# Gate's and up's LoRA by pairs of samples from a pre-split table, and new orders of work at two changes of stage

**Trace summary.** How to read it: one execution, slowest core, us unless ns; L and a number is a source line. 1 busy time by engine, 2 the same in 40 slices (tenths; PEclk the granted TensorE clock), 3 DMA queues, 4 the chain that set the end, 5 groups by cost and what they waited for, 6 DMA issues and landing times.

```text
span 745.1 us, 11097 instructions
## 1 busy us (share of the span) xinstructions
PE 713.5 (96%) x3762; PEld 611.7 (82%) x3762; DVE 583.8 (78%) x1008; ACT 289.7 (39%) x526; POOL 289.2 (39%) x537
## 2 busy tenths in 40 slices
PE   8789999999999999989899999999999999879997
PEld 8677788888888888868678888888888888669996
DVE  8868877888887888699898979797878795655553
ACT  3443423343334343334353333342424242335554
POOL 5936423242324232450337162525344331324541
PEclk9899999999999999999999999999999999989999
DMA  8485612121222121413723132222212142203432
GB/s 228 104 139 164 161 57 86 57 85 58 86 84 85 58 86 56 86 29 113 254 75 114 53 106 71 81 80 67 88 62 84 31 130 83 91 11 104 128 113 93
DMA packets 82024, 69.72 MB, mean 94 GB/s; under 512 B 43184, under 2 KB 65712, under 8 KB 81968
## 3 DMA queue, kind: packets, MB, share of 16 engines
q1 hardware_dynamic: 73328, 46.44, 21.5%
q0 software_dynamic: 8320, 22.56, 10.1%
q10 hardware_dynamic: 320, 0.02, 0.0%
HBM read 60.09 MB, written 8.91 MB: 93 GB/s over the span
## 4 chain that ended last, share of the span: by engine, by line
PE 81%; DVE 10%; issue 6%; ACT 2%; DMA 1%; POOL 0%; POOLq 0%; DVEq 0%; ACTq 0%
PE bank L1552 35%; PE bank L1673 21%; PE bank L1560 7%; PE bank L1683 4%; PE bank L1810 3%; PE bank L1816 3%; PE bank L1848 2%; PE bank L1789 1%; DVE XC L1040 1%; PE bank L1505 1%; DVE hid L1164 1%; PE bank L1529 1%; DVE hs L1170 1%; PE bank L1493 1%; DMA BR<-in_L_cond_Bu_dram,boffs 1%
## 5 line engine op out<-in xcount | busy, mean ns | idle before, releaser
L1552 PE MATMUL bank<-XC,WC 128*128 128x512 f32 x1344 | 333.3, 394 | 12.2 <-DVE XC L1040 4.6
L1552 PEld LDWEIGHTS bank<-XC,WC 128*128 128x128 f32 x1344 | 244.4, 189 | 60.8 <-issue 7.0
L1673 PE MATMUL bank<-hs,wds 128*128 128x512 f32 x768 | 190.6, 398 | 6.8 <-DVE wds L1123 4.1
L1673 PEld LDWEIGHTS bank<-hs,wds 128*128 128x128 f32 x768 | 145.2, 192 | 36.9 <-DVE wds L1123 4.5
L464 POOL DMA_INDIRECT BR<-in_L_cond_Bu_dram,boffs x64 | 72.5, 1132 | 253.0 <-DVE BL L1117 238.4
L464 POOL DMA_INDIRECT BR<-in_L_cond_Bg_dram,boffs x64 | 75.8, 1184 | 89.4 <-DVE BL L1117 73.6
L726 ACT ACTIVATE hs<-hid 128x512 fp32r<-128x512 f32 x64 | 40.3, 630 | 164.3 <-DVE hid L1164 109.1
L1181 DVE TENSOR_TENSOR XA<-bank,XA 128x512 f32<-128x512 f32 x128 | 86.4, 686 | 18.6 <-PE bank L1673 16.2
L720 ACT ACTIVATE hid<-hid 128x512 f32<-128x512 f32 x48 | 30.4, 633 | 152.6 <-DVE hid L1147 83.1
L1560 PEld LDWEIGHTS bank<-UT,BL 128*128 128x128 f32 x512 | 76.4, 189 | 9.6 <-issue 0.9
L1560 PE MATMUL bank<-UT,BL 128*128 128x256 f32 x512 | 81.7, 282 | 0.6 <-DVE BL L1117 0.4
(11 more groups left out here) (184 smaller groups left out, 874.7 us busy)
## 6 DMA issues: line engine op xcount, KB each, us to landing
RW<-in_L_cond_Wg_dram SPq DMA_DIRECT2D x16, 512.0 KB, 3.5
RW<-in_L_cond_Wu_dram SPq DMA_DIRECT2D x16, 512.0 KB, 3.5
RD<-in_L_cond_Wd_dram SPq DMA_DIRECT2D x16, 512.0 KB, 3.4
out_dram<-XB SPq DMA_DIRECT2D x16, 256.0 KB, 2.1
XB<-in_x_dram SPq DMA_DIRECT2D x8, 256.0 KB, 6.9
x1park<-XB SPq DMA_DIRECT2D x8, 256.0 KB, 5.0
x2park<-XA SPq DMA_DIRECT2D x8, 256.0 KB, 2.4
XA<-x1park SPq DMA_DIRECT2D x4, 512.0 KB, 6.9
```

Source lines behind the costliest of these rows:

```text
L1552: last = nc.tensor.matmul(psum[:, :], WC[:, t, left, a, k, :], XC[:, right, b, k, :], start=(first and k == 0 and n == 0), stop=(k == 1 an ...
L1673: last = nc.tensor.matmul(psD[j % 2][:, :], by_feature(wds[:, f, a, :])[:, j % KT, :], hs[:, f, b, j // KT * 512:(j // KT + 1) * 512], sta ...
```

**Old kernel.**

- median of 3 executions: 746.84 us (744.89 to 747.26)
- profiled execution: 746.99 us, span 745.1 us, mean granted TensorE clock 0.984
- TensorE busy: 713.5 us (96%), 3762 matmuls
- VectorE busy: 583.8 us (78%)
- ScalarE busy: 289.7 us (39%)
- GpSimd busy: 289.2 us (39%)
- line 1560, LoRA matmuls 128x256: 512, 81.7 us busy
- line 1117 VectorE / line 685 ScalarE, split of B: 64 each, 44.1 / 39.7 us
- line 464 GpSimd, gathers of B: 128, 148.3 us

**Computes.**

```python
B, T, D = 32, 64, 512        # x: (32, 64, 512); hidden 2048, 8 adapters, rank 16
def lora_linear(x, W, A, B, idx):              # layer 1
    base = einsum('bsd,df->bsf', x, W)
    return base + einsum('bsr,brf->bsf', einsum('bsd,bdr->bsr', x, A[idx]), B[idx])
x = x + (einsum('bct,bcd->bdt', x, w0[i7]) + bias[i7][:, :, None])   # layer 0
gate, up = lora_linear(x, Wg, Ag, Bg, i7), lora_linear(x, Wu, Au, Bu, i7)
x = x + lora_linear(silu(gate) * up, Wd, Ad, Bd, i7)                 # layer 1
x = x + (einsum('btd,od->bto', x, W2) + einsum('btr,bor->bto', xa, B2[i6]) * s[i6][:, None, None])  # xa = x A2[i6]
x = x + einsum('bct,bcd->bdt', x, w3[i198])                          # layer 3
```

**Change tried.** B of gate and up is loaded once a unit of the first half (256 columns of all 128 adapter rows), split once into a high and a low part, and stored to a table in DRAM with the high rows above the low rows. `gather_b` fetches from it, for a pair of samples, 96 rows (three blocks of 32: high, high and low rows of B, by the offsets) straight into BL, which now has three places of four pairs; there are 8 gathers for each projection and unit instead of 4, and no copy or subtraction behind them. `lora` issues four matmuls of 128 columns and 96 rows for each group, where there were four of 256 columns and 128 rows. `select` and `u_own` place and mask the rank activations by pairs to match (high, low, high), so one matmul gives three partial products and the product of the two low parts falls away. At the change of halves and ahead of the last stage the orders on VectorE, ScalarE and TensorE change; the tables of layer 2's B are made in unit 12 instead of unit 4.

```diff
...
+                def load_b(unit):
+
+                    if unit == 1:
+
+                        sp.wait_ge(s_l0, PAIRS)
+                    elif unit:
+                        sp.wait_ge(s_bl, unit)
+                    for w in range(2):
+                        sp.dma_start(b_raw[min(unit, 1)][:, w, :], b_rows[w][:, unit * QT:(unit + 1) * QT]).then_inc(s_bld, 16)
+
+                def store_b(unit):
+                    sp.wait_ge(s_bl, unit + 1)
+                    for w in range(2):
+                        sp.dma_start(btab[w][unit].rearrange("(a p) f -> p a f", a=2),
+                                     b_split[min(unit, 1)][:, :, w, :].bitcast(f32)).then_inc(s_bst, 16)
...
+                    if unit + 1 < UNITS:
+                        store_b(unit + 1)
+                    if unit + 2 < UNITS:
+                        load_b(unit + 2)
                     if unit + 2 < ALL:
...
-                def gather_b(b):
-                    unit, rows = b // 2, (bg_rows, bu_rows)[b % 2]
-                    if b:
-                        pool.wait_ge(s_bl, 2 * b)
+                def gather_b(b, half):
+
+                    unit = b // 2
                     h, i = unit // UNITS, unit % UNITS
-                    for q in range(HQ):
-                        at = HQ * h + q
+                    if half == 0 and h == 0 and b % 2 == 0:
+                        pool.wait_ge(s_bst, 32 * (unit + 1))
+                    if b == 0:
+                        if half == 0:
+                            pool.wait_ge(s_poffs, 1)
+                        else:
+
+                            pool.wait_ge(s_u, 1)
+                    elif half == 0:
+                        if b >= 2:
+                            pool.wait_ge(s_prod, 8 * (b - 2) + 8)
+                        if b == 2 * UNITS:
+                            pool.wait_ge(s_u, 3)
+                    else:
+                        pool.wait_ge(s_prod, 8 * (b - 1) + 7)
+                    place = b_place(b, half)
+                    for c in range(HP // 2):
+                        at = HP * h + HP // 2 * half + c
                         nc.gpsimd.indirect_dma_start(
-                            BR[:, q, :], None, rows,
-                            bass.IndirectOffsetOnAxis(boffs[:, at:at + 1].bitcast(u32), 0),
-                            element_offset=i * QT).then_inc(s_br[q // 2], 16)
+                            BL[0:PROWS, place, c, :].bitcast(f32), None, btab[b % 2][i],
+                            bass.IndirectOffsetOnAxis(poffs[0:PROWS, at:at + 1].bitcast(u32), 0)).then_inc(s_bin[place], 16)
 
                 def adapters(n, count):
                     values = nc.values_load_multi_w_load_instructions(idx[0:1, 0, n:n + count], [mybir.EngineType.Pool],
@@ -514,26 +569,22 @@
...
-                gather_b(0)
-                gather_b(1)
+                gather_b(0, 0)
                 for unit in range(ALL):
                     h, i = unit // UNITS, unit % UNITS
-                    if unit == 0:
-                        gather_b(2)
-                        select_ad(0, cols)
-                        gather_b(3)
-                        continue
+                    b = 2 * unit
+                    gather_b(b, 1)
+                    gather_b(b + 1, 0)
                     select_ad(unit, cols)
+                    gather_b(b + 1, 1)
                     if unit + 1 == ALL:
                         continue
-                    gather_b(2 * unit + 2)
                     if i == UNITS - 1:
                         cols = adapters(2 * HP, 8) + adapters(2 * HP + 8, 8)
                         for q in range(HQ):
                             select_a(1, q, cols)
...
-                def b_high(b, piece):
-                    act.wait_ge(s_br[piece], 32 * (b + 1))
-                    if b % (2 * UNITS) == 0:
-
-                        act.wait_ge(s_u, 2 * (b // (2 * UNITS)) + 1)
-                    else:
-                        act.wait_ge(s_prod, 8 * (b - 1) + 7 + piece)
-                    at = slice(2 * piece, 2 * piece + 2)
-                    nc.scalar.activation(BL[:, 0, at, :], BR[:, at, :], ACT.Copy).then_inc(s_bh, 1)
+                def b_high(unit):
+
+                    act.wait_ge(s_bld, 32 * (unit + 1))
+                    if unit == 0:
+                        act.wait_ge(s_l0, 1)
+                    else:
+
+                        act.wait_ge(s_l0, PAIRS)
+                        act.wait_ge(s_bst, 32 * unit)
+                    nc.scalar.activation(b_split[min(unit, 1)][:, 0, :, :], b_raw[min(unit, 1)], ACT.Copy).then_inc(s_bh, 1)
 
...
+                def pair_rows():
+
+                    link(nc.vector.tensor_tensor(pick2, idxf.rearrange("p (d n) -> p d n", n=2),
+                                                 own2[:, :].unsqueeze(1).to_broadcast([P, PAIRS, 2]), ALU.mult))
+                    link(nc.vector.tensor_reduce(bsum2, pick2, X, ALU.add))
+                    link(nc.vector.tensor_scalar(bsum2, bsum2, float(RANK), row_pf[:, 2:3], ALU.mult, ALU.add))
+                    nc.vector.tensor_copy(poffs[:, :], bsum2).then_inc(s_poffs, 1)
...
+
+                    if t == U:
+                        dve.wait_ge(s_wl[G], w + 1)
+                    elif w:
+                        dve.wait_ge(s_wl[U], w)
                     nc.vector.tensor_tensor(s1, a21, a22, ALU.add).then_inc(s_comb[t], 1)
...
-                def b_low(b, piece):
-                    dve.wait_ge(s_bh, 2 * b + piece + 1)
-                    at = slice(2 * piece, 2 * piece + 2)
-                    nc.vector.tensor_tensor(BL[:, 1, at, :], BR[:, at, :], BL[:, 0, at, :].bitcast(f32),
-                                            ALU.subtract).then_inc(s_bl, 1)
+                def b_low(unit):
+                    dve.wait_ge(s_bh, unit + 1)
+                    nc.vector.tensor_tensor(b_split[min(unit, 1)][:, 1, :, :], b_raw[min(unit, 1)],
+                                            b_split[min(unit, 1)][:, 0, :, :].bitcast(f32), ALU.subtract).then_inc(s_bl, 1)
 
...
-                        UT[:, j, t * 512:(t + 1) * 512].rearrange("p (q n t) -> p q n t", q=2, n=DS),
-                        u_bank(h, m)[:, :].rearrange("p (q n t) -> p q n t", q=2, n=DS),
-                        own[:, :].unsqueeze(1).unsqueeze(3).to_broadcast([P, 2, DS, POS]), ALU.mult).then_inc(s_um, 1)
+                        UT[0:PROWS, j, t * 512:(t + 1) * 512].rearrange("p (x n t) -> p x n t", x=HP // 2, n=2),
+                        u_bank(h, m)[0:PROWS, :].rearrange("p (x n t) -> p x n t", x=HP // 2, n=2),
+                        own2[0:PROWS, :].unsqueeze(1).unsqueeze(3).to_broadcast([PROWS, HP // 2, 2, POS]), ALU.mult).then_inc(s_um, 1)
...
-                    if unit:
+                    if i:
                         p_combine(unit)
                     sum_u2(n)
+                    if unit and i == 0:
+                        p_combine(unit)
                     if i:
                         wd_low(unit - 1)
                         hs_low(unit - 1, 0, 1, 4)
-                    b_low(2 * unit, 1)
                     raw_low(U, unit)
-                    if unit == 1:
+                    if unit in (1, UNITS):
 
                         sum_u3(n)
                         sum_half22(n, tmp[:, 3, :], 1)
                     sums_low(U, unit)
                     if i:
                         ad_low(unit - 1)
-                    if unit != 1:
+                    if unit not in (1, UNITS):
                         sum_u3(n)
                         sum_half22(n, tmp[:, 3, :], 1)
...
@@ -1349,18 +1413,19 @@
                     up_window(unit)
                     if unit == UNITS - 1:
                         n = 2 * unit + 1
-                        wd_low(unit)
+                        ad_low(unit)
                         sum_c12(n, tmp[:, 1, :])
+                        evict(unit, 0)
                         gated(unit, n, 1, 4, 4)
-                        ad_low(unit)
+                        evict(unit, 1)
                         hs_low(unit, 0, 1, 4)
-                        evict(unit, 0)
-                        evict(unit, 1)
                         a_low(1, 0)
                         a_low(1, 1)
-                        a_sum(1)
                         evict(unit, 2)
                         evict(unit, 3)
+                        xc_low(1, T3)
+                        a_sum(1)
+                        t1_sum(1)
                         xc_low(1, T2)
                         xc_low(1, B22)
                         a_low(1, 2)
@@ -1378,12 +1443,10 @@
                         evict(unit, 7)
                         u_own(1, 0)
                         u_own(1, 1)
-                        xc_low(1, T4)
                         u_own(1, 2)
                         u_own(1, 3)
+                        xc_low(1, T4)
                         ud_mask(0)
-                        b_low(2 * unit + 2, 0)
-                wd_low(ALL - 1)
 
```

(128 more changed lines are left out.)

91 lines of the change are left out of this document (51 added, 40 removed).

**Forecast.** TensorE sets the pace in the sixteen units (busy 236.1 of 240 us); 9 us from narrower matmuls plus 7 us from the orders, with the first unit cancelling, make 16 us: 731 us, 721 to 743 in 8 of 10 cases.

**Effect.** The edit saved 1.6% of the run time.

| | before | after |
|---|---|---|
| median of four executions | 746.27 us (744.89 to 747.26) | 734.63 us (733.62 to 734.75) |
| profiled execution, span | 746.99, 745.1 | 734.75, 732.8 |
| mean granted TensorE clock | 0.984 | 0.992 |

The ratio is 0.9842 (95% interval 0.9823 to 0.9862): 11.8 us less, by the interval 10.3 to 13.2. Ratios, and the gains in us given with them, are of mean times; the medians themselves differ by 11.6 us. A second set of executions of the changed kernel gave 733.67 us, ratio 0.9835 (0.981 to 0.9859).

A forecast was written before the change was run, and what follows sets the result against it.

The forecast's parts named there:

- The narrower matmuls: Gate and up LoRA: a group of four falls from 0.47 to 0.40 us; 128 groups save 9 us.
- The orders: Change of halves and ahead of the last stage: 7 us back of 11 us lost to idle TensorE and lower clock.
- The copies of B: Inside a unit, copies and subtractions of B leave ScalarE and VectorE, where they are off the path; no gain counted.
- The start: First unit: fewer waits and the new split of B on VectorE about cancel.
- strongest rival: LoRA matmuls of 128 columns take 0.15 us each, groups 0.59 us: 15 us lost against 7 saved, 755 us; slower 0.08.

**Why the prediction held, and which of its steps did not.**

The prediction was 731 us (721 to 743), faster. The kernel took 734.63, 11.8 us less than before where 16 were forecast. Direction and range were right; the terms were not. The main cause of the gain is that TensorE waits less for VectorE and keeps its clock behind fewer waits: 5.6 us by the new orders, 2.0 to 2.5 us by the lighter VectorE. The narrower matmuls, forecast as the largest term, gave about 3.

**The narrower matmuls: forecast 9 us, measured about 3.** The step was: a group of four LoRA matmuls falls from 0.47 to 0.40 us, 128 groups give 9 us. The group did fall to 0.40 us. What failed is that the group was priced by itself. The group of four with 128 columns that the forecast was taken from, 0.36 us in the old kernel's trace, had the same bill behind it: the six matmuls of 256 columns there have 0.96 us in the trace, the same six without such a group ahead of them 0.88. In the changed kernel the six products of 512 columns behind a LoRA group went from 1.39 to 1.43 us, since their weights had to be loaded behind 128 columns and not behind 256: the loads of such a group start 110 to 113 ns apart and the loads of LoRA groups in no trace less than 108, while the second matmul of nearly every group starts only about 60 ns behind the first. A whole unit of 8 groups gained 0.16 us (35.88 to 35.72), 0.02 us a group. With the columns of the old kernel's matmuls halved and nothing else, the time fell by 3.4 us (ratio 0.9954, 0.9931 to 0.9977). The other side was measured too: with two matmuls of 256 columns in place of four of 128, the same columns in all, the kernel took 710.23 us in a single execution, 24.4 less, and each matmul left out was worth 0.107 us in a unit without a stall and 0.095 over the whole. At this size TensorE pays for the number of matmuls with a load each, not for their columns.

The Trainium skill, "TensorE: Matmul & The Clock Gate", section "LDWEIGHTS (loading the stationary operand)", puts a weight load at its columns divided by 1.2, in ns, whatever the number of rows. Its estimate for 128 columns is 107 ns; the run with half the matmuls agrees, with 0.107 us each, and so do the loads' starts, 110 to 113 ns apart, and the group, which takes 0.40 us with 96 rows and 0.39 to 0.40 with 128. The same page of the Trainium skill, section "Back-to-back issue gap", gives about 81 ns for a matmul of 128 columns in a stream of loads and matmuls; here a group of four takes 0.40 us, 100 ns each, and more with what the next group pays, so for these operands the measurement decides.

**The orders: forecast 7 us, measured 5.6.** With the new orders alone the old kernel took 739.96 us, ratio 0.9925 (0.9898 to 0.9951). The size is about right, the place was half wrong. The forecast looked at the ten us in which the second half starts, and these hardly changed (the same work took 10.00 us before and 9.50 after, TensorE idle 2.46 and 2.24). The gain there was some 25 us earlier, in a wait that the forecast had not listed: at the end of unit 7 TensorE waited 3.00 us for VectorE's split of the down weights, and its clock fell behind it, so that twelve matmuls took 4.6 us instead of 3.0. With the down weights' split ahead of the last split of the hidden activations (`hs`) on both engines, wait and low clock are gone. With the LoRA by pairs alone, which takes 28.5 us of work from VectorE, the wait was still 3.05 us: the order removed it, not the lighter load. Of this the change of halves gave part back (5.3 to 6.7 us ahead while the down projection runs, 5.2 when unit 8 starts), through a new wait of 1.2 us for the split of the LoRA's A, ahead of which two more pieces of work now stand on VectorE. By the traces this end gave 2.2 us, and the larger part, 4.5 us, was ahead of the last stage, where the forecast had it: before, two parts of the last down projection took 4.5 and 4.6 us at a fallen clock, with the orders alone 2.99 and 3.00. There too part was given back: 16.0 us ahead at the last down matmul, 11.7 at layer 2's first, 0.7 of it as a LoRA-down group now stands behind that matmul, the rest because the last such group waits 2.78 us for a sum on VectorE that stands behind the last eviction, and the clock falls behind that wait.

**The copies of B: forecast "off the path inside a unit", in fact worth 2.0 to 2.5 us.** In most units that was right. In units 1, 4 and 9 VectorE was late as it was, and there its work was on the path. With 52 useless reductions of 0.68 us put back in the places of the subtractions the changed kernel went from 733.67 to 736.19 us; units 1, 4 and 9 grew by 2.1, 0.6 and 0.8 us and those between and behind them by 0.1 us at most. Of the 2.1 us 1.5 are a low clock behind a wait, which the old kernel did not show there, so the waits alone are 2.0 us. TensorE's share of busy time, 236.1 of 240 us, had averaged over them.

**The start: forecast to cancel, in fact a loss of about 1 us.** The first LoRA group of gate and up came at 52.42 to 54.41 us in five traces with the new LoRA part and at 51.64 to 52.91 in three with the old one, 1.1 us later in the mean. The clear part lies between layer 0's first 48 matmuls and the first product, 7.07 to 7.24 us instead of 6.21 to 6.46: the rows of the gather (`pair_rows`) and the first split of B stand there on VectorE ahead of the splits that TensorE waits for (5.2 us of wait instead of 4.6). The 48 matmuls themselves took 6.80 to 8.22 us in the five and 6.91 to 7.72 in the three, which tells no difference.

**The sum.** The LoRA by pairs alone gave 6.0 us (about 3 by width, 2.0 to 2.5 by VectorE's relief, less about 1 at the start; the rest was not split up, and the move of layer 2's B, which may be part of it, was not tried alone), the orders alone 5.6, and 11.6 is the whole of the measured 11.8. So neither half is the main cause by itself. What moved the time is mostly waits of TensorE for VectorE and the clock behind them, 5.6 by the orders and 2.0 to 2.5 by the lighter VectorE; the change in the matmuls themselves is the smaller part. The prediction landed in its range because a term three times too large stood beside one forecast as nothing. Its strongest rival, 0.15 us for a matmul of 128 columns, did not occur: the group of four took 0.40 us.

**What to carry to other kernels.**

Price a short matmul together with what follows it: compare a whole period of the loop, not the group. Where each matmul has its own weights of 128 columns, halving its moving columns from 256 to 128 buys next to nothing (0.02 to 0.03 us for four), and merging two matmuls into one buys a load each, here 0.107 us; a layout for pairs that keeps the number of matmuls does not use the chance.
An engine at 80% of busy time is off the path only in the units where the bottleneck does not wait for it; list the period of each unit, and the one that is longer by 1 us is where relief counts. When an order is changed to pull work ahead, look for the operation that was pushed back: here two new waits, of 1.2 and 2.8 us, took back nearly a third.

**What the runs showed of the hardware.**

Two weight loads of 128 columns in LoRA groups never started less than 108 ns apart in the eight traces, and in the changed kernel's groups mostly 110 to 113 ns, while a matmul of 128 columns could start about 60 ns behind another.
The start-to-start time of matmuls does not add up from single groups: a group of four with 128 columns takes 0.40 us, and the next six products, of 512 columns, 0.04 to 0.05 us more than behind matmuls of 256 columns.
The number of rows of the weights, 96 or 128, made no difference to the group (0.40 and 0.39 to 0.40 us).
A wait of 3.0 us of TensorE cost another 1.6 us behind it: twelve matmuls took 4.60 to 4.62 us instead of 3.04, with a granted clock of 0.87 in the 13 us around it, where full is 2.4 GHz and the low level 1.2. A wait of 2.77 us on the way to layer 2 was in one trace followed by no such fall (six and twelve matmuls in 0.82 and 1.59 us), one of 2.78 us in another was (1.35 and 2.59 us).
Twice as many indirect gathers (256 of 96 rows, median 0.92 us each on GpSimd, 2.5 us from issue to landing at least) appear in no wait of TensorE.
